# Block table turned into byte offsets once; KV pages addressed as bytes

**Profile.** One profiled execution on the slowest core, in us unless ns is written; L12 is line 12 of the kernel. 1 busy time (PEld: TensorE's weight loads), 2 busy tenths in 40 slices (PEclk: granted clock), 3 DMA queues, 4 the chain that ended last, 5 costly groups with the idle time before them and its releaser, 6 DMA issues.

```text
span 1240.5 us, 28146 instructions
## 1 busy us (share of the span) xinstructions
PE 1185.2 (96%) x8010; PEld 1038.8 (84%) x8010; DVE 833.7 (67%) x1743; ACT 680.5 (55%) x1581; POOL 742.2 (60%) x572
## 2 busy tenths in 40 slices
PE   7976999999999989999999999999999999799998
PEld 5622788888888889989998989998999998588887
DVE  7575577777777867777776877776777778722221
ACT  4154343444343477777777777777777778312121
POOL 1210699999999965565565655655555557644443
PEclk9998999999999999999999999999999999899999
DMA  9354753454535579999999999999999999767774
GB/s 340 112 203 155 215 138 88 129 138 128 139 77 145 141 208 279 279 299 286 288 289 278 294 285 289 295 289 291 291 285 304 295 297 353 222 206 219 203 221 122
DMA packets 253873, 282.61 MB, mean 228 GB/s; under 512 B 56037, under 2 KB 208613, under 8 KB 253830
## 3 DMA queue, kind: packets, MB, share of 16 engines
q1 hardware_dynamic: 244614, 257.38, 69.8%
q10 hardware_dynamic: 9216, 24.72, 6.8%
HBM read 235.74 MB, written 46.27 MB: 227 GB/s over the span
## 4 chain that ended last, share of the span: by engine, by line
POOL 29%; issue 18%; SPq 17%; PE 15%; DMA 6%; DVE 2%; ACT 2%; POOLq 1%; ACTq 0%; DVEq 0%
POOL att_k_lo L1070 11%; SPq L590 8%; POOL prj_rstd L1058 6%; POOL prj_qn L1062 5%; SPq L598 4%; DMA all_room_a<-inv_scratch 4%; POOL prj_ta L1052 4%; PE pa_pair L1146 4%; PE pa_pair L107 3%; PE pa_pair L109 3%; PE pa_pair L108 3%; POOL prj_rs L1056 2%; SPq L576 2%; POOL all_room_a L1084 2%; PE pa_pt L1127 2%
## 5 line engine op out<-in xcount | busy, mean ns | idle before, releaser
L1275 DVE CUSTOM_DVE_ANT_1 att_neg<-att_mask,pa_pair 128x576 f32<-128x576 f32 x256 | 192.8, 753 | 117.6 <-PE pa_pair L109 113.7
L1499 ACT ACTIVATE att_prob<-att_neg,att_nmax 128x544 f32<-128x544 f32 x256 | 191.4, 748 | 111.1 <-DVE att_nmax L1275 104.0
L1070 POOL TENSOR_TENSOR att_k_lo<-att_kT,att_k_hi 128x544 fp32r<-128x544 f32 x128 | 173.8, 1357 | 130.7 <-ACT att_k_hi L1525 130.7
L1070 POOL TENSOR_TENSOR att_k_lo<-all_room_a,att_k_hi 128x544 fp32r<-128x544 f32 x124 | 168.7, 1363 | 125.8 <-ACT att_k_hi L1525 125.5
L1327 DVE COPY att_pT<-pa_pt 128x512 f32<-128x512 f32 x256 | 175.9, 687 | 34.0 <-PE pa_pt L1127 34.0
L107 PE MATMUL pa_pair<-prj_wt_hi,early_xT_lo 128*128 128x512 f32 (+1 forms) x512 | 180.3, 352 | 8.4 <-DVE prj_wt_lo L1337 8.4
L108 PE MATMUL pa_pair<-prj_wt_lo,early_xT_hi 128*128 128x512 f32 (+1 forms) x512 | 174.5, 341 | 0.0
L109 PE MATMUL pa_pair<-prj_wt_hi,early_xT_hi 128*128 128x512 f32 (+1 forms) x512 | 173.0, 338 | 0.0
L107 PE MATMUL pa_pair<-att_k_hi,att_q_lo 128*128 128x288 f32 (+1 forms) x512 | 168.8, 330 | 1.0 <-POOL att_k_lo L1070 1.0
L1127 PE MATMUL pa_pt<-all_ident,att_prob 128*128 128x128 f32 x1024 | 154.0, 273 | 1.5 <-ACT att_prob L1499 1.5
L1127 PEld LDWEIGHTS pa_pt<-all_ident,att_prob 128*128 128x128 f32 x1024 | 121.4, 141 | 34.9 <-issue 23.4
(11 more groups left out here) (147 smaller groups left out, 2655.6 us busy)
## 6 DMA issues: line engine op xcount, KB each, us to landing
all_room_a<-in_k_cache_t SPq DMA_DIRECT2D x256, 128.0 KB, 3.1
att_kT<-in_k_cache_t SPq DMA_DIRECT2D x256, 128.0 KB, 3.2
all_room_b<-in_L_cond_v_cache SPq DMA_DIRECT2D x166, 128.0 KB, 3.5
att_vc<-in_L_cond_v_cache SPq DMA_DIRECT2D x160, 128.0 KB, 3.7
q_scratch<-prj_qst SPq DMA_DIRECT2D x64, 256.0 KB
o_scratch<-att_ost SPq DMA_DIRECT2D x32, 512.0 KB, 5.6
all_room_a<-o_scratch SPq DMA_DIRECT2D x32, 512.0 KB, 3.6
all_room_a<-inv_scratch SPq DMA_DIRECT2D x32, 512.0 KB, 5.4
```

The source lines that it names most:

```text
L1070: g.tensor_tensor(k_lo[j % SPLITS][:], kT[j // HK % 2][:, :, j % HK, :], f32(k_hi[j % SPLITS][:]), ALU.subtract).then_inc(k_split, 1)
L1275: v.tensor_tensor_reduce(halves[0], halves[1], ps[j % 2][:, :, 0:KA], 1.0, 3.0e38, ALU.add, ALU.min, nmax[j % 2][:]).then_inc(maxed, 1)
L1499: act.activation(prob[j // GROUP % 2][:, j % GROUP, :], neg[j % 2][:, 0:KEYS], ACT.Exp, bias=nmax[j % 2][:, 0:1], scale=-1.0, accum_out=to ...
```

**Starting point.**

| | us |
|---|---|
| time before, median of 3 | 1247.74 (1242.88 to 1255.49) |
| the profiled execution, its own time | 1242.32 |
| its span | 1240.5 |
| PE / PEld / DVE / ACT / POOL busy | 1185.2 / 1038.8 / 833.7 / 680.5 / 742.2 |
| granted TensorE clock, mean | 0.988 |
| 600 to 1000 us: PE busy, mean DMA share, GB/s | 393.96, 0.99, 290 |

**Computes.**

```python
x = x + _L0_cond_ref(x, itok_B_0_15, L0_cond_weights)
x = x + _L1_cond_ref(x, itok_B_0_2, L1_cond_W, L1_cond_lora_A, L1_cond_lora_B_w)
x = x + _L2_cond_ref(x, L2_cond_weight, itok_B_3_7)
x = x + _L3_cond_ref(x, Wq, Wk, Wv, Wo, q_norm_w, k_norm_w, k_cache, v_cache, itok_Bx16_0_63, itok_B_207_1644)
# _L3_cond_ref, HQ = 32, HK = 8, D = 128, PAGES = 64, PSIZE = 32, NPP = 16; k_cache, v_cache: (PAGES, PSIZE, HK, D)
q, k, v = x @ Wq.T, x @ Wk.T, x @ Wv.T          # q and k then get rmsnorm and rope
kc = k_cache[block_table].reshape(bsz, L, HK, D)  # block_table: (32, 16), numbers 0 to 63; L = 512
vc = v_cache[block_table].reshape(bsz, L, HK, D)
k_all = jnp.concatenate([kc, k], axis=1)
v_all = jnp.concatenate([vc, v], axis=1)
scores = jnp.where(valid, einsum('bqhd,bkhd->bhqk', q, k_all) * SCALE, -1e30)
o = jnp.einsum('bhqk,bkhd->bqhd', softmax(scores), v_all)
return jnp.einsum('bse,de->bsd', o, Wo)
```

**Change tried.** VectorE multiplies the table of 512 page numbers by 131,072, the bytes of a page, once, at the head of the projection stage, as the first thing it does there; SyncE waits for that instead of for the table's transfer. The registers then hold byte offsets, and each page transfer takes a flat view of the cache as bytes, from that offset, with the tile's side viewed as bytes too. Rows and sizes of the transfers are as before (128 rows of 1 KB for a key page, 32 rows of 4 KB for a value page).

```diff
--- before.py
+++ after.py
@@ -27,6 +27,7 @@
 F32 = mybir.dt.float32
 F32R = mybir.dt.float32r
 I32 = mybir.dt.int32
+U8 = mybir.dt.uint8
 ALU = mybir.AluOpType
 ACT = mybir.ActivationFunctionType
 AX_X = mybir.AxisListType.X
@@ -57,6 +58,7 @@
 ACT_PAGES = 6
 ST = QS + S
 THETA, EPS = 10000.0, 1e-6
+PAGE_BYTES = 4 * D * HK * PS
 SCALE = float(1.0 / np.sqrt(D))
 HALF = D // 2
 MASKED = 1e30
@@ -574,8 +576,13 @@
 def pages_of(nc, table, b, first, count, engine):
 
     return nc.values_load_multi_w_load_instructions(table[0:1, bass.ds(b * NPP + first, count)], engines=[engine],
-                                                    min_val=0, max_val=PAGES - 1,
+                                                    min_val=0, max_val=(PAGES - 1) * PAGE_BYTES,
                                                     skip_runtime_bounds_check_because=IN_RANGE)[1]
+
+
+def page_at(cache, offset, rows):
+
+    return cache.rearrange("g a b c -> (g a b c)").bitcast(U8)[bass.ds(offset, PAGE_BYTES)].rearrange("(r x) -> r x", r=rows)
 
 
 def load_new_keys(eng, q_d, k_d, b, q, tile, q_sem, sem):
@@ -584,18 +591,15 @@
     eng.dma_start(tile[:, NPP].rearrange("p h t -> p (h t)"), k_d[bass.ds(b, 1)].rearrange("a d x -> (a d) x")).then_inc(sem, 16)
 
 
-def load_key_page(eng, inp, tile, j, page, sem):
-
-    k_pages = inp["k_cache_t"].rearrange("g d h s -> g d (h s)")
-    eng.dma_start(tile[:, j].rearrange("p h t -> p (h t)"),
-                  k_pages[bass.ds(page, 1)].rearrange("a d x -> (a d) x")).then_inc(sem, 16)
-
-
-def load_value_page(eng, inp, tile, j, page, sem):
-
-    v_pages = inp["L3_cond_v_cache"].rearrange("g s h d -> g s (h d)")
+def load_key_page(eng, inp, tile, j, offset, sem):
+
+    eng.dma_start(tile[:, j].rearrange("p h t -> p (h t)").bitcast(U8), page_at(inp["k_cache_t"], offset, D)).then_inc(sem, 16)
+
+
+def load_value_page(eng, inp, tile, j, offset, sem):
+
     r = slice(j % PPT * PS, (j % PPT + 1) * PS)
-    eng.dma_start(tile[r, j // PPT, :], v_pages[bass.ds(page, 1)].rearrange("a s c -> (a s) c")).then_inc(sem, 16)
+    eng.dma_start(tile[r, j // PPT, :].bitcast(U8), page_at(inp["L3_cond_v_cache"], offset, PS)).then_inc(sem, 16)
 
 
 def load_head(eng, inp, c, tile, sem):
@@ -742,6 +746,7 @@
 
         q_staged = m.sem("q_staged")
         ids_in = m.sem("ids_in")
+        offsets_made = m.sem("offsets_made")
         stored = [m.sem(f"stored{i}") for i in range(2)]
 
         lens_ready = m.sem("lens_ready")
@@ -872,7 +877,7 @@
                 load_head(sp, inp, 1, wn[1][:], w_in[1])
 
                 sp.dma_start(table[:], inp["itok_Bx16_0_63"].rearrange("(a b) j -> a (b j)", a=1)).then_inc(ids_in, 16)
-                sp.wait_ge(ids_in, 16)
+                sp.wait_ge(offsets_made, 1)
 
                 def body(it, j, tail):
                     n, c, t, slot = it * P_UNROLL + j, it * 2 + j // TT, j % TT, j // TT
@@ -1265,6 +1270,8 @@
             def _(dve):
                 v = nc.vector
 
+                dve.wait_ge(ids_in, 16)
+                v.tensor_scalar(table[:], table[:], float(PAGE_BYTES), None, ALU.mult).then_inc(offsets_made, 1)
                 for i in range(2):
                     v.memset(ps[i][:, 1, KB:KA], 0.0).then_inc(padded, 1)
                 v.tensor_copy(lens[:], len_i[:]).then_inc(lens_ready, 1)
```

**Effect.** Change in run time: -0.79%.

| | before | after |
|---|---|---|
| median of 22 runs each, us | 1245.18 (1232.1 to 1255.49) | 1232.2 (1226.43 to 1244.98) |
| ratio, 95% interval | | 0.9921 [0.9896, 0.9945] |
| the profiled execution, us | 1242.32 | 1232.28 |
| its span, us | 1240.5 | 1230.5 |

The ratio compares only the fast runs of either kernel, so it isn't the quotient of the two medians. It puts the gain at 9.8 us (6.8 to 12.9). Compared once more, with 10 further runs of the kernel after, the ratio was 0.9889 [0.9849, 0.9929], or 13.8 us.

A forecast was written before the change was run, and what follows sets the result against it. The prediction took SyncE's queue, which issues page transfers, to bound attention, with TensorE and the transfers next. 1247.7 us less 22 in attention plus 3 in projection gave 1229 us, between 1208 and 1250.

The forecast's parts named there:

- the chain of waits: Attention: through a whole 19.2 us batch it runs on SyncE's queue alone, so the issuing queue sets the pace.
- the removed register operation and its gap: SyncE's queue, each key page: 0.04 us plus a gap of 0.04 us; 16 pages give back about 1.3 us a batch.
- The ceiling: Attention: once key pages come in time, TensorE and the transfers, already busy 99% of the time, take over.
- ScalarE's wait for key pages: Attention: 0.9 us a batch because pages are issued late; 27 us over 30 batches, 0.8 of it counted, 22 us.
- The late start: Projection: VectorE waits for the table before splitting the first weights, so TensorE begins some 6 us later; net 3 us lost.
- a later wait of 3.1 us: Projection: TensorE's wait at 153.8 us, expected to absorb half of its later beginning.
- 32 early key pages: Key pages issued ahead of the attention loop: expected 2.6 us sooner, off the path.
- faster by over 1%: Whole kernel: the outcome given a chance of 0.62, against 0.27 for within 1% and 0.11 for slower by over 1%.
- The multiply itself: VectorE's multiply of the page table at the head of the projection stage, estimated at 0.6 us.
- dearer byte transfers: SyncE's queue: byte transfers 0.04 us dearer cancel nearly all saving, 0.1 us gives about 1290 us; slower by over 1%: 0.11.

**Why the prediction was right in direction and too large in size.**

**The main cause.** The change shortens the work of SyncE's queue in attention, which had set the pace of each batch. 26 page transfers a batch are issued there, one after the other; key pages were issued 0.516 us apart and are now 0.475. In two traces of either kernel a batch took 19.07 and 19.17 us before and 18.83 and 18.80 after, and the attention stage 611.1 us on average before and 603.2 after, 7.9 us less. That is most of the measured gain of 9.8 us (6.8 to 12.9), in a second comparison 13.8 (8.9 to 18.8). With two idle steps added to the queue ahead of each key page, and nothing else, a batch took 19.59 us and attention 625.5. Most of the gain in attention comes with the byte view itself, which made the product on the queue cheaper; what leaving the product out adds is seen in the spacing of the pages and not clearly in the time. What stands between 7.9 us and the whole gain isn't settled: the unchanged stages scatter by as much (the adapter stage ended at 109.7 to 116.8 us in eight traces).

**Who sets the pace: right, on evidence that was partly luck.** The forecast read it off the chain of waits, which ran on the queue alone for a whole batch although TensorE was busy 98.5% of the time. A batch near 650 us, or almost any in a second trace, would have shown GpSimd in that chain. What holds in both traces is that the queue never had to wait for more than 1.8 us in 550 while the batches took 19.1 us. Had TensorE been the limit, taking work from the queue would have changed nothing; it took 7.9 us off attention, and two idle steps ahead of each key page put 22 us on it (603.2 to 625.5). The Trainium skill, "Perfetto Trace Analysis", section "What "DMA-bound" means", names the issuing queue as a limit of its own, apart from the DMA engines: a track solid with DMA instructions, whose length is descriptor generation and not data movement. The trace agrees in part: the queue waited 1.8 us in 550, but it wasn't solid with transfers, as register loads took 21.4% of the batch read and short gaps 18.2%.

**What a page gives back: twice what was measured.** The forecast took the removed register operation and its gap at face value, 0.08 us a page. The instruction that issues the transfer then took 381 ns and not 333, and 0.04 us was left, 0.65 us over 16 pages where 1.3 had been forecast. Bytes aren't to blame: with the byte views kept and the product put back it took 333 ns again, and so it did behind two idle semaphore steps. So some 0.05 us of this instruction's time goes when small steps stand ahead of it. By the Trainium skill, "Perfetto Trace Analysis", section "DMA Instruction — HWDGE (DVE, Sync)", the profiled time of such an instruction starts once its semaphores are satisfied and includes a wait to lock the descriptor generator; a shorter wait behind other steps would fit, and these runs don't show that wait apart.

**Where the saving comes from: the product got cheaper first.** The forecast gave the whole saving to the missing product. With the byte views and the product in place the kernel took 1239.95 us, ratio 0.9945 [0.9912, 0.9978] to the kernel before: 6.9 us of the gain were there already, and 6.5 of the 7.9 us in attention (604.6 us in one trace). The product was a 33 ns operation with shorter gaps where it had been one of 37, pages 0.500 us apart. Leaving it out altogether brought them to 0.475. Nothing in the trace of before could tell that the view decides which operation makes the product, and these runs don't show whether it is the bytes or the flat form that does it.

**The ceiling: named, but put too high.** The forecast said that TensorE would take over once the queue was faster, and took ScalarE's wait for key pages, 0.9 us a batch, as the room, of which it counted 0.8, 22 us. That wait did nearly go (19.8 us to 4.3 in the same 420 us), but attention gained 7.9 us. A wait of ScalarE isn't a wait of TensorE: heads are prepared ahead and part of it was slack. With no value pages issued on SyncE's queue in the loop, the queue waiting 160.8 of 550 us and transfers at 0.77, a batch still took 18.60 us with TensorE busy without a break. So the room was 19.1 - 18.6 = 0.5 us a batch, some 16 us over 32 batches, and the change took about half of it.

**The late start: right in size, wrong in cost.** The forecast had TensorE begin the projection 6 us later, as VectorE waits for the table, with half absorbed by a later wait of 3.1 us and 3 us lost. It began 10.5 us after the stage's first instruction where it had been 4.8, 5.7 us later. But the stage as a whole took 324.1 and 323.6 us against 323.0 and 324.1: nothing was lost. With the multiply moved to GpSimd TensorE began at 4.8 us again, stood 3.5 us later on, and the stage took 323.8. The forecast read what could be absorbed from TensorE's wait; the wait that counts is ScalarE's for a store of values, which stands ahead of it. It took 5.9 and 6.5 us in the two traces before and 6.3 with the multiply on GpSimd, as much as the late start, and was absent or 0.8 us in the two traces after. The store waits behind 32 early key pages, whose last issue ended 26.6 us after the stage began before and 24.6 after.

**The sum.** 22 us of gain in attention were 7.9, 3 us of loss in the projection were none, so 19 us forecast stand against 10 to 14 measured: inside the range, but not by the terms as they were sized: gain and loss were both put too high, and 2 to 6 us of the measured gain lie outside either. That the two oversized terms partly cancelled is luck. The likeliest outcome named, faster by over 1%, stays on the line: 0.8% in the first comparison, 1.1% in the second. The multiply itself took 0.41 us where 0.6 had been estimated. The danger named for the other side, dearer byte transfers, didn't come.

**What to carry to other kernels.**

A queue that issues small transfers back to back can set the pace beside a TensorE that is 98% busy. Ask the queue's own waits over many batches, and don't rest on the chain of waits of one. Expect a removed queue step to give back less than its own rows say, since the issuing instruction can grow by half of that, and measure it by the spacing of transfers; and measure the ceiling, which is the next engine's unbroken period, by taking work off the queue until it waits. An early wait on an engine costs nothing if the stage stalls as long later for another reason, on whichever engine that stall stands. When an edit changes two things, here the form of the view and the missing product, run one without the other.

**What the runs showed of the hardware that I had not expected.**

- The same issuing instruction for a key page (128 rows of 1 KB) took 333 ns with a register or semaphore step ahead of it and 381 ns without, for float32 and bytes alike as far as both were run (float32 only with the step). For value pages (32 rows of 4 KB) on SyncE's queue, which had no such step in either kernel, it was 371 ns before and 371 after, float32 and then bytes. On ScalarE's queue, where a register load stands ahead of every value page, the same transfers took 322 ns in both kernels, with a product before and without after.
- Issued faster, transfers landed later: key pages 0.555 us apart took 2.9 us from issue to landing (median), 0.516 apart 3.2, 0.475 apart 4.3 in the kernel after (3.8 with the multiply on GpSimd, 4.5 in the second trace). After the change the 16 pages of a batch take 7.5 us on the queue at best and 8.3 to 8.4 on average, before 8.3 and 8.9 to 9.1, so in either kernel a part goes into stalls of the issuing instruction.
- The table's 2 KB took 5.8 us to arrive, the multiply of its 512 numbers on one partition 0.41 us.
